# Four graph layers on one core: 32-column masks as weights in three quadrants, layer 3's dot product on TensorE, and the bf16 matmuls on zeros taken out

**Trace summary.** How to read it: one execution, slowest core, us unless ns; L and a number is a source line. 1 busy time by engine, 2 the same in 40 slices (tenths; PEclk the granted TensorE clock), 3 DMA queues, 4 the chain that set the end, 5 groups by cost and what they waited for, 6 DMA issues and landing times.

```text
span 5399.8 us, 123941 instructions
## 1 busy us (share of the span) xinstructions
PE 4819.2 (89%) x33687; PEld 4070.6 (75%) x33883; DVE 3197.4 (59%) x8546; ACT 2511.5 (47%) x6225; POOL 3296.9 (61%) x3343
## 2 busy tenths in 40 slices
PE   2888898889998999899999999999899999999994
PEld 1666666656666666699999999999788888888883
DVE  5344444432333233377777777777587887778776
ACT  2343443433333333366666666666454454445441
POOL 0777777767777777655555555555365665556651
PEclk7898888887888888799999999999787787779776
DMA  5444444445555555544444444444343443334442
GB/s 185 137 144 144 142 144 145 142 123 157 165 167 161 163 165 165 149 123 119 122 120 119 122 119 120 122 118 122 97 125 115 122 133 116 115 118 133 118 118 68
DMA packets 470945, 715.32 MB, mean 132 GB/s; under 512 B 154099, under 2 KB 363636, under 8 KB 470772
## 3 DMA queue, kind: packets, MB, share of 16 engines
q0 software_dynamic: 159936, 436.95, 28.4%
q1 hardware_dynamic: 185300, 142.92, 9.0%
q10 hardware_dynamic: 125664, 134.92, 7.6%
HBM read 598.82 MB, written 115.61 MB: 132 GB/s over the span
## 4 chain that ended last, share of the span: by engine, by line
PE 54%; issue 14%; POOL 12%; DVE 9%; DMA 7%; DVEq 3%; ACT 1%; SPq 1%; POOLq 0%; ACTq 0%
POOL rows L502 12%; PE ps_odd L574 6%; DMA rows<-table,idx 4%; PE ps_even L574 4%; PE ps_even L580 3%; PE ps_edge L600 3%; PE ps_node L518 3%; PE ps_edge L628 3%; PE ps_node L519 3%; PE ps_edge L627 3%; PE ps_edge L626 3%; PE ps_edge L640 2%; PE ps_edge L750 2%; PE ps_even L582 2%; PE ps_odd L580 2%
## 5 line engine op out<-in xcount | busy, mean ns | idle before, releaser
L502 POOL DMA_INDIRECT rows<-table,idx x3332 | 3295.3, 989 | 1910.8 <-issue 1060.7
L1352 ACT ACTIVATE arena<-rows,sh 128x64 f32<-128x64 f32 x2499 | 629.1, 335 | 654.3 <-PE ps_even L585 350.6
L574 PEld LDWEIGHTS ps_even<-hot,rows 128*128 128x128 f32 x5292 | 727.2, 211 | 131.8 <-DVE acc L955 50.0
L574 PE MATMUL ps_even<-hot,rows 128*128 128x64 f32 x5292 | 720.2, 291 | 50.1 <-DMA rows<-table,idx 25.6
L574 PEld LDWEIGHTS ps_odd<-hot,rows 128*128 128x128 f32 x4704 | 608.5, 200 | 120.3 <-issue 52.4
L574 PE MATMUL ps_odd<-hot,rows 128*128 128x64 f32 x4704 | 607.8, 279 | 37.6 <-DMA rows<-table,idx 33.8
L600 PE MATMUL ps_edge<-arena,m_sums 128*128 128x384 f32 (+1 forms) x882 | 458.8, 638 | 113.5 <-DMA arena<-in_rbf 113.2
L984 DVE SCALAR_TENSOR_TENSOR rows<-ps_edge,ew,rows 128x256 f32<-128x256 f32 x833 | 393.8, 482 | 246.6 <-PE ps_edge L628 208.4
L750 PE MATMUL ps_edge<-zeros,ident 128*128 128x512 bf16 x1568 | 495.1, 416 | 15.3 <-issue 6.4
L929 DVE TENSOR_TENSOR hot<-iota,rel 128x192 f32<-128x192 f32 (+1 forms) x1176 | 391.1, 343 | 152.3 <-PE ps_even L585 56.8
L627 PE MATMUL ps_edge<-wc_lo,split 128*128 128x256 f32 x1666 | 469.4, 282 | 0.0
(11 more groups left out here) (212 smaller groups left out, 10473.1 us busy)
## 6 DMA issues: line engine op xcount, KB each, us to landing
r<-arena ACTq DMA_DIRECT2D x294, 192.0 KB
r_sb<-r SPq DMA_DIRECT2D x294, 192.0 KB
rows<-table,idx POOLq DMA_INDIRECT x3332
arena<-in_raw SPq DMA_DIRECT2D x496, 96.0 KB
h_t_in<-h_t ACTq DMA_DIRECT2D x196, 128.0 KB
h_t<-h_new_t ACTq DMA_DIRECT2D x147, 128.0 KB
table<-t_out ACTq DMA_DIRECT2D x98, 128.0 KB
arena<-in_rbf SPq DMA_DIRECT2D x147, 48.0 KB
```

Source lines behind the costliest of these rows:

```text
L502: pool.indirect_dma_start(rows[:, t, :], None, table[l], bass.IndirectOffsetOnAxis(ap=idx[:, t:t + 1], axis=0)).then_inc(rows_in[k], 16)
L574: mm = pe.matmul(out[:, c, :], rows[:, t, c * P:(c + 1) * P], hot[:, t, :], start=(first and c == 0), stop=last, skip_group_check=True)
L1352: ins = act.activation(u_ring[:, ring_of(k) + t - t0, 5 + x, :], rows[:, t, (1 + x) * C:(2 + x) * C], ACT.Identity, scale=sh[:, t, 1 + x:2 ...
```

**Timings so far.**

- median of 3 runs: 5413.88 us (5405.11 to 5414.88)
- profiled execution, time: 5401.84 us
- its span on the core: 5399.8 us
- mean granted TensorE clock: 0.873
- busy: PE, PEld, DVE, ACT, POOL: 4819.2, 4070.6, 3197.4, 2511.5, 3296.9 us
- line 750, PE busy: 495.1 us, x1568
- line 1352, ACT busy: 629.1 us, x2499
- line 502, POOL busy: 3295.3 us, x3332

**Reference program.**

```python
h = relu(layernorm(x))
# layer 0: neighbour sum weighted by edge_val, two 256x256 matmuls, leaky relu, row norm
nb = segment_sum(edge_val[:, None] * h[src], dst);  out = h @ W1.T + b1 + (nb + nb * h) @ W2.T + b2
# layer 1: plain neighbour sum
out = relu(h @ W1.T + segment_sum((h @ W2.T)[src], dst))
# layer 2: a message per edge from a two-layer net of 64 edge features, then a sum, a norm, two matmuls
aggr = segment_sum(relu(h[src] + edge_emb), dst)
# layer 3: x0, x1 are 64 scalars and 64 vectors (3 components) of up[src]; tpw (E, 4, 64) from a small net
m0e = tpw[:, 0] * x0 * sh0 + tpw[:, 3] * einsum("ecx,ex->ec", x1, sh1) * inv3
m1e = tpw[:, 1][..., None] * x0[..., None] * sh1[:, None, :] + tpw[:, 2][..., None] * x1 * sh0[:, None, None]
msg0, msg1 = segment_sum(m0e, dst), segment_sum(m1e, dst)
# then 64x64 matmuls, a polynomial, matmuls, and statistics over all nodes
```

**Modification.**

`WIN` goes from 64 to 32. The sum is turned round: the mask (32 columns) is the weights and the rows (256 columns) are streamed, and the tiles j = 0, 1, 2 of a group write to the partitions 32j to 32j+31 of one PSUM area `ps_parts`. ScalarE copies that area to `parts` in SBUF (two buffers), and two more matmuls (`pe_fold`) with `parts` as weights and `stacked` (three or four 32x32 identities on top of one another) streamed add the tiles up and bring the features back into partitions. `ve_add` then waits on `folded`. Layer 3's product with `sh` and the sum over the three components go into the matmuls: `u_ring` now holds `tpw` times each component apart, and three matmuls a tile with the masks `hot4` 1 to 3 as weights add them up. `act_xp` and `pe_keep_warm` go.

```diff
-WIN = 64
+WIN = 32
-WARM = (4, 2)
...
+        parts = sb("parts", [P, 2, D])
+        stacked = sb("stacked", [P, WIN])
...
-        ps_even = psum("ps_even", [P, 2, 2 * P])
-        ps_odd = psum("ps_odd", [P, 2, 2 * P])
+        ps_sum = psum("ps_sum", [P, 2, D])
+        ps_fold = psum("ps_fold", [P, 2, D])
...
     # pe_sum
-            if nw == 1:
-                pe.wait_ge(added, it * NG + k - 1 + NG)
+            pe.wait_ge(parts_out, (it * NG + k) * nw + w + NG * nw)
+
+            def part(j):
+                return ps_parts[j * WIN:(j + 1) * WIN, :]
+
+            if l < 3:
+                for j in range(n):
+                    mm = pe.matmul(part(j), hot[:, t0 + j, :], rows[:, t0 + j, :], start=True, stop=True, skip_group_check=True)
             else:
...
+                for j in range(n):
+                    q = ring_of(k) + j
+                    pe.matmul(part(j), hot4[:, q, 0, :], u_ring[:, q, 0:4, :], start=True, stop=False, skip_group_check=True)
+                for x in range(3):
+                    for j in range(n):
+                        q = ring_of(k) + j
+                        out = part(j).rearrange("p (b c) -> p b c", c=C)[:, 0:2 + x:1 + x, :]
+                        mm = pe.matmul(out, hot4[:, q, 1 + x, :], u_ring[:, q, 4 + x:8:3 - x, :], start=False, stop=(x == 2),
+                                       skip_group_check=True)
             mm.then_inc(summed, 1)
+
+        def pe_fold(pe, it, k, w, nw):
+            n = GROUPS[k][1]
+            g = (it * NG + k) * nw + w
+            pe.wait_ge(parts_out, g + 1 + NG * nw)
+            pe.wait_ge(added, g + NG * nw)
+            for c in range(2):
+                mm = pe.matmul(ps_acc[:, c, :], parts[0:n * WIN, k % 2, c * P:(c + 1) * P], stacked[0:n * WIN, :],
+                               start=True, stop=True, skip_group_check=True)
+            mm.then_inc(folded, 1)
...
     # pe_edges: in layers 2 and 3 the fold of k-2 ahead of the sum of k-1; in 0 and 1 that of k-1 behind the sum of k
+                if l >= 2:
+                    pe_fold_behind(pe, it, k, 2, first)
                 node(2 * k)
                 if l < 2:
-                    pe_keep_warm(pe, WARM[l])
                     pe_sum(pe, l, it, k, 0, 1)
+                    pe_fold_behind(pe, it, k, 1, first)
...
     # ve_u
-            ve.wait_ge(xp_done, i * NG + k + 1)
+            ve.wait_ge(rows_in[k], (it + 1) * 16 * n)
+            ve.wait_ge(summed, (it * NG + k - RING + 1 + NG) * nw)
-            ve.tensor_tensor(xc, xc, u[:, :, 6, :], ALU.add).then_inc(u_step, 1)
-            ve.tensor_tensor(u[:, :, 0:8:4, :], tp[:, 0:n, 0:2, :], x[:, :, 0:1, :].broadcast_to([P, n, 2, C]), ALU.mult)
-            ve.tensor_tensor(xc, xc, u[:, :, 7, :], ALU.add).then_inc(u_step, 1)
+            ve.tensor_tensor(u[:, :, 0:8:7, :], tp[:, 0:n, 0:2, :], x[:, :, 0:1, :].broadcast_to([P, n, 2, C]), ALU.mult)
             ve.tensor_tensor(u[:, :, 1:4, :], tp[:, 0:n, 2:3, :].broadcast_to([P, n, 3, C]), x[:, :, 1:4, :], ALU.mult)
-            ve.tensor_tensor(xc, tp[:, 0:n, 3, :], xc, ALU.mult).then_inc(u_done, 1)
+            ve.tensor_tensor(u[:, :, 4:7, :], tp[:, 0:n, 3:4, :].broadcast_to([P, n, 3, C]), x[:, :, 1:4, :], ALU.mult).then_inc(u_done, 1)
...
-        def act_xp(act, i, it, k, nw):
...
+        def act_parts(act, it, k, w, nw):
+            n = GROUPS[k][1]
+            g = (it * NG + k) * nw + w
+            act.wait_ge(summed, g + 1 + NG * nw)
+            act.wait_ge(folded, g - 1 + NG if nw == 1 else g + NG * nw)
+            act.copy(parts[0:n * WIN, k % 2, :], ps_parts[0:n * WIN, :]).then_inc(parts_out, 1)
```

More of the change, by code:

```diff
@@ L489, in pool_setup @@
             pool.tensor_copy(iota[:, :], iota_i).then_inc(s_const, 1)
+            pool.wait_ge(s_const, 6)
+            pool.tensor_tensor(stacked[:, :], ident[:, 0:WIN], ident[:, WIN:2 * WIN], ALU.add).then_inc(s_const, 1)
+            pool.wait_ge(s_const, 7)
+            pool.tensor_tensor(stacked[:, :], stacked[:, :], ident[:, 2 * WIN:3 * WIN], ALU.add).then_inc(s_const, 1)
+            pool.wait_ge(s_const, 8)
+            pool.tensor_tensor(stacked[:, :], stacked[:, :], ident[:, 3 * WIN:4 * WIN], ALU.add).then_inc(s_const, 1)
             pool.wait_ge(s_flag_part, 1)
@@ L563, in pe_sum @@
             pe.wait_ge(hot_ready, (it * NG + k) * nw + (w + 1))
-            if nw == 1:
-                pe.wait_ge(added, it * NG + k - 1 + NG)
-            else:
[L568 to L585, removed]
@@ L588, in pe_mlp, with pe_fold_behind @@
+        def pe_fold_behind(pe, it, k, by, first):
+            if k >= by:
+                pe_fold(pe, it, k - by, 0, 1)
+            elif not first:
+                pe_fold(pe, it - 1, k - by + NG, 0, 1)
         def pe_mlp(pe, l, i, stage, m):
@@ L744, in pe_edges @@
                 node(2 * k + 1)
[L746 to L751, removed]
         def pe_close(pe, l):
+            last = layer_its[l][1] - 1
             if l >= 2:
-                pe_sum(pe, l, layer_its[l][1] - 1, NG - 1, 0, 1)
+                pe_fold(pe, last, NG - 2, 0, 1)
+                pe_sum(pe, l, last, NG - 1, 0, 1)
+            pe_fold(pe, last, NG - 1, 0, 1)
         def run_layer(eng, l, nw, edges, parts, close=None):
@@ L948, in ve_add @@
                 g = it * NG + k
-                ve.wait_ge(summed, g + 1 + NG)
+                ve.wait_ge(folded, g + 1 + NG)
                 ve.wait_ge(added, g + NG)
@@ L952, in ve_add @@
                 g = (it * NG + k) * nw + w
-                ve.wait_ge(summed, g + 1 + NG * nw)
+                ve.wait_ge(folded, g + 1 + NG * nw)
                 ve.wait_ge(added, g + NG * nw)
-            ve.tensor_tensor(acc[:, :, bass.ds(start, WIN)], acc[:, :, bass.ds(start, WIN)], ps_acc(k),
+            ve.tensor_tensor(acc[:, :, bass.ds(start, WIN)], acc[:, :, bass.ds(start, WIN)], ps_acc,
                              ALU.add).then_inc(added, 1)
@@ L1460, in build, with act_parts_behind, act_close @@
                      [(9, act_a), (9, act_load_ht), (17, act_y_t), (19, act_o)]]
+        def act_parts_behind(act, it, k, first):
+            if k:
+                act_parts(act, it, k - 1, 0, 1)
+            elif not first:
+                act_parts(act, it - 1, NG - 1, 0, 1)
+        def act_close(act, l):
+            if l >= 2:
+                act_parts(act, layer_its[l][1] - 1, NG - 1, 0, 1)
         def act_edges(act, l, it, nw, node, first):
@@ L1493, in act_edges @@
                     act_relu_msg(act, i, k)
+                    act_parts_behind(act, it, k, first)
                     act_x_hi(act, *ahead(i, k + 3))
                     node(2 * k + 1)
-                else:
-                    if l == 3 and k + 1 < NG:
-                        act_xp(act, i, it, k + 1, 1)
+                elif l == 3:
+                    node(2 * k)
+                    act_parts_behind(act, it, k, first)
+                    node(2 * k + 1)
+                else:
                     node(2 * k)
                     node(2 * k + 1)
+                    act_parts(act, it, k, 0, 1)
         def act_layer(act, l, nw):
```

54 lines of the change are left out of this document (18 added, 36 removed).

**Forecast.** GpSimd's issue was taken to bound layers 0 and 1, TensorE layers 2 and 3. 5401.8 + 7 (layers 0 and 1) - 50 (layer 2) - 274 (layer 3) + 6 (ends) = 5091, given as 5100 us; range 5000 to 5360.

**Effect.** Run time went down by 3.6%.

The changed kernel takes 5212.02 us (median of 4 runs, 5208.32 to 5215.88) against 5409.49 us (5397.7 to 5414.88): a ratio of 0.9638, 95% interval 0.9619 to 0.9657. It is faster, inside the range, and 112 us above the 5100 that was forecast. The profiled execution took 5208.3 us, 193.5 less than before, where the sum had 311 less.

What follows compares the result with a forecast made beforehand.

Steps and rivals of the forecast that it cites:

- The case as summed: Whole kernel: the forecast terms hold as added up, giving 5000 to 5170 us; chance 0.58.
- the round-trip rival: Layer 3: sum, copy, fold, addition and mask over three engines bind it at 26 us an iteration, about 5215 us; chance 0.13.
- GpSimd paces layers 0 and 1: Layers 0 and 1: GpSimd's own issue, 1.26 us a gather, sets the time, not TensorE; +7 us for both.
- their 495 us are worth nothing: Layers 0 and 1: the removed bf16 matmuls lay in time that GpSimd covers, so removing their 495 us gains nothing.
- Quadrants side by side: The new sum: passes of three tiles in three quadrants run together, 0.66 us a sum against 1.51 one after another.
- no overlap: The new sum: quadrants run one after another, layer 2 +184 and layer 3 +345, about 5955 us; chance 0.09.
- partial overlap: The new sum: a tile's second pass holds the next tile, layer 2 +68, layer 3 -85, about 5410 us; chance 0.07.
- the quarter: Layers 2 and 3: by the skill's 2.38 times, packed streaming grows by a quarter, some 5190 us in all.
- nothing on TensorE waits there: Layer 2, ScalarE: the copy of k-1 ahead of `act_x_hi` of k+3 holds up nothing on TensorE.
- a lighter VectorE: Layer 2: smaller mask and addition give back half of TensorE's 1.4 us wait, -0.6 us an iteration, -30 us.
- The 0.9 added for overlap: Layer 3: 0.9 us added to GpSimd's 22.8 because two close engines never overlap fully, giving 23.7 us an iteration.
- ScalarE's 623 us: Layer 3: ScalarE loses 51 x 0.335 us an iteration, 623 us in all, counted as nothing since it lay beside TensorE.

**Why the prediction was right or wrong.**

The case as summed had 5000 to 5170 us, and the measured 5212 lie outside that. They lie inside the range only because it reached up to 5360 for rivals that didn't happen; that room took in an error of 136 us in layer 2. The 5212 us are within 3 us of what the round-trip rival had (5215), and that is chance: it supposed 26 us an iteration in layer 3, which took 23.6, and the excess was in layer 2.

**GpSimd paces layers 0 and 1: right.** +5 and -3 us against +7 in all, at clocks 0.63 and 0.74 where a mean above 0.58 was asked for in layer 1. The step that "their 495 us are worth nothing" holds for the changed kernel (0.7 us) and would have been wrong of the old one by 30 us. The Trainium skill (TensorE: Matmul & The Clock Gate, "Why this matters for your kernels") asks to leave no idle gaps between matmul bursts. The clocks agree (0.85 with the zeros in layer 0, 0.63 without), and with the light new sums the lower clock costs nothing.

**Quadrants side by side: right**, and the rivals of no overlap and partial overlap are out (1.42 against 0.56 us). The sum costs 0.56 us where 0.66 was taken, the fold 0.43 in the mean where 0.45 was. The Trainium skill (TensorE: Matmul & The Clock Gate, Part 3) has 2.38 times for three 32-column tiles. These passes show 2.5 times on the whole sum and 3.0 on the streaming, so the quarter that the prediction worked out by that figure did not come.

**Layer 2: wrong, and on the other side: +86 us against -50.** The step that failed is the sentence that the copy "stands ahead of `act_x_hi` of k+3, which is used a step later; nothing on TensorE waits there". The cast's result is indeed used by TensorE a step later, but VectorE stands between: `ve_x_lo` waits for it at once, in order, in front of the addition, the node work and the next messages. TensorE's stall behind the messages was forecast to fall by 0.6 us an iteration and rose: `pe_z` with its waits went up by 2.0. Moving the cast ahead gives back 1.7 of it, 84 us of the run time. The two kernels built on the one before lose 136 us by the wait and the copy together and 29 by the copy alone. The forecast for layer 2 was 136 us too low; 84 of them are this step. The other 52, about 1 us an iteration, are the balance of three terms. The saving on TensorE's own lines was larger than forecast (1.12 us an iteration for 0.4). Against it stand +0.62 in node work and +0.35 in `pe_a`, which the prediction's sum had at nothing beyond the two changes of shape in its 0.66. Of the node work's part the fold's place is the cause: with the fold beside the sum node work fell by 0.54, and the fold itself rose by 0.28. What makes the 0.35 in `pe_a` was not taken apart. And the term of 0.6 us an iteration, 30 us, for a lighter VectorE didn't come: with the cast ahead, TensorE still waits 59.4 us where it waited 47.7. Why that wait isn't below the old one was not taken apart; putting the addition into VectorE's idle time before `ve_x_lo` brought it from 62.0 to 51.0.

**Layer 3: right in size (-279 against -274), in part by luck: two terms were off and cancel.** The gather was taken to stay at 1.043 us and went to 0.974, so GpSimd's pace is 21.7 and not 22.8 us. The 0.9 added for overlap was 1.9: the round-trip rival's mechanism, the addition behind node work, was there, less dear than it was priced, and the addition ahead of the node work took it away (-92 us in the layer). So the floor was reachable, below the bound that the prediction set. VectorE's prices held: 559 ns for `hot4`, 255 for the mask, 218 for the addition. That ScalarE's 623 us were worth nothing in themselves is not shown: no run takes them out alone.

**Ends: small, as forecast.** The three stretches between the layers' windows grew by 6 us together, where +6 was forecast for four. The stretch behind the last window is 8 us shorter; why was not looked into.

**What to carry to other kernels.**

When an instruction that waits goes into an in-order queue, follow what stands behind it through every engine, also where its final reader is a step away: in the kernel before, a wait and a copy of 0.35 us on a ScalarE that was busy for two thirds of the time cost 136 us through VectorE and TensorE, and nothing read the copy. When a change takes away a bottleneck, the next one is often order and not work: 212 us were left in the order of four calls after this change. And filler work that holds the clock is to be tried with and without after each change, since its worth (30 us with the old sums, nothing with the new) belongs to the work beside it.

**What the runs showed of the hardware.**

- fp32 matmuls with 32 weight columns in three column quadrants, 128 rows, 256 columns streamed, all into one PSUM area of 256 columns: six passes in 0.56 us with the change of shape, 1.42 in one quadrant. Two tiles cost the same 0.56. The three first passes begin within 0.02 us of one another.
- An indirect gather's time on GpSimd was 1.043 us in layer 3 before and 0.974 after, though VectorE's busy share rose from 79% to 82%. What shortened it was not tried.
- Of the granted clock: layer 0 ran at a mean of 0.63 with TensorE 83% busy, and at 0.85 with the zeros, for the same time.
